# Context attention stream: where norm roots and maxima are computed, and where the shared PSUM bank is used

### What does this kernel compute?

```python
x = x + L0_xcond(layernorm(x), ctx, ctx, tau, delta, Wq, bq, Wk, bk, Wv, bv, Wo, bo)
x = x + L0_ffn(layernorm(x), ...)     # cap = 0: layernorm(layernorm(x)) * ln_g + ln_b
x = x + L1_xcond(layernorm(x), ctx, ctx, tau, delta, ...)
...

def xcond(q, k, v, tau, delta, ...):   # B 4, L = S = 512, H = 16 heads of E = 16
    qh, kh, vh = (heads of q @ Wq.T + bq, k @ Wk.T + bk, v @ Wv.T + bv)
    scores = einsum('blhe,bshe->bhls', qh, kh) * tau + delta
    a = softmax(scores / sqrt(E))
    return einsum('bhls,bshd->blhd', a, vh) @ Wo.T + bo
```

### Which lines change?

GpSimd takes over the norm roots and the split of the maxima from VectorE, as chains of single operations (its chain for a root has 15 operations and more around it, where VectorE fused two into one). VectorE keeps the statistics. The elementwise operations of GpSimd over 1024 columns become two over 512. The slots of the uses of the shared bank move: most now lie on units u with u mod 4 = 1, which have neither a score nor a value. The first half of `k` moves from slot -56 to -17, behind both halves of `q` (-32 and -23, before -33 and -9), the second half from -12 to -6, and the values' projection from -25 and -6 to 8.5 and 15.9, after the job's first unit.

```diff
@@ slots
-            for n, slot in enumerate((-122, -120)):
-                order.put(at + slot + 0.5, "stat1", j, n)
-            for n in range(8):
-                order.put(at - 118 + 2.5 * n + 0.5, "root1", j, n)
-            order.put(at - 98, "lift", j)
-            order.put(at - 97, "gain", j)
+            for n in range(2):
+                order.put(at - 116 + 3 * n + 0.5, "stat1", j, n)
+            order.put(at - 110, "root1", j)
+            order.put(at - 104, "lift", j)
+            order.put(at - 103, "gain", j)
         if b == 0:
-            order.put(at - 60, "fold", j)
...
-        for n in range(4):
-            order.put(at - 80 + 3 * n + 0.5, "root", j, n)
-        order.put(at - 66, "apply", j)
-        order.put(at - 64, "bias", j)
-        for c, (k_at, n_at, q_at, v_at) in enumerate(((-56, -43, -33, -25), (-12, -40, -9, -6))):
+            order.put(at - (117.1 if j else 60), "fold", j)
+        for n in range(2):
+            order.put(at - 84 + 3 * n + 0.5, "stat", j, n)
+        order.put(at - 78, "root", j)
+        order.put(at - 70, "apply", j)
+        order.put(at - 69, "bias", j)
+        k_slots = ((-58, -57), (-55, -54)) if j == 0 else ((-17.1, -16.1), (-6.3, -5.3))
+        for c, (k_at, n_at, q_at, v_at) in enumerate(zip(k_slots, (-43, -39.5), ((-32.5, -31.5), (-23.5, -22.5)),
+                                                         (8.5, 15.9))):
...
-            order.put(at + HG * NT * (g + 1) + 2.1, "turn", j, g)
-            order.put(at + LAG + 7 + 16 * g + 13.3, "select", j, g)
+            order.put(at + HG * NT * (g + 1) + 2.9, "turn", j, g)
+            order.put(at + LAG + 21 + 16 * g, "select", j, g)
...
-        for c in range(DC):
-            order.put(at + LAG + 45 + 32 * c + 0.3, "back", j, c)
-            order.put(at + (106, 112)[c] + 0.3, "outp", j, c)
+        for c, (b_at, o_at) in enumerate(((69, 117), (101, 119.3))):
+            order.put(at + b_at, "back", j, c)
+            order.put(at + o_at, "outp", j, c)
@@ vector engine: newton() and the root and root1 steps go, and
-                elif kind == "split_max":
-                    dve.wait_ge(k["maxed"], upto("max", j, HG * NT * (n + 1) - 1))
...
-                    link(v.tensor_scalar(k["mp"][:, :, 0, :], k["mx"][:, u % 2], -1.0, None, ALU.mult))
-                    v.scalar_tensor_tensor(k["mp"][:, :, 1, :], k["mx"][:, u % 2], -1.0, k["mp"][:, :, 0, :], ALU.mult,
-                                           ALU.subtract).then_inc(k["maxdone"], 1)
@@ gpsimd
+            def root(out):
+
+                link(g.tensor_scalar(k["half"][:], k["var"][:], EPS, None, ALU.add))
+                link(g.tensor_scalar(out.bitcast(I32), k["half"][:].bitcast(I32), -0.5, float(0x5F3759DF), ALU.mult,
+                                     ALU.add))
+                link(g.tensor_scalar(k["half"][:], k["half"][:], -0.5, None, ALU.mult))
+                for _ in range(3):
+                    link(g.tensor_tensor(k["scr"][:], out, out, ALU.mult))
+                    link(g.tensor_tensor(k["scr"][:], k["scr"][:], k["half"][:], ALU.mult))
+                    link(g.tensor_scalar(k["scr"][:], k["scr"][:], 1.5, None, ALU.add))
+                    link(g.tensor_tensor(out, k["scr"][:], out, ALU.mult))
...
+                if kind == "root":
+                    pool.wait_ge(k["stated"], j + 1)
+                    if j:
+                        pool.wait_ge(k["applied"], upto("apply", j - 1))
+                    link(g.tensor_copy(k["var"][:], k["mv"][:, :, 1]))
+                    root(k["rs"][:])
+                    link(g.tensor_tensor(k["shift"][:], k["mv"][:, :, 0], k["rs"][:], ALU.mult))
+                    g.tensor_scalar(k["shift"][:], k["shift"][:], -1.0, None, ALU.mult).then_inc(k["rooted"], 1)
+                elif kind == "root1":
...
+                elif kind == "split_max":
+                    u = order.number[(kind, j, n)]
+                    pool.wait_ge(k["maxed"], upto("max", j, HG * NT * (n + 1) - 1))
+                    if u:
+                        pool.wait_ge(k["turned"], u)
+                    link(g.tensor_scalar(k["mp"][:, :, 0, :], k["mx"][:, u % 2], -1.0, None, ALU.mult))
+                    link(g.tensor_tensor(k["mp"][:, :, 1, :], k["mx"][:, u % 2], k["mp"][:, :, 0, :], ALU.add))
+                    g.tensor_scalar(k["mp"][:, :, 1, :], k["mp"][:, :, 1, :], -1.0, None, ALU.mult)\
+                        .then_inc(k["maxdone"], 1)
```

More of the change, by code:

```diff
@@ L1473, in close, with before @@
         return self
+    def before(self, kind, *step):
+        at = self.steps.index(step)
+        return sum(s[0] == kind for s in self.steps[:at])
     def upto(self, kind, job=0, n=0):
@@ L1498, in context_attention_phase @@
         if l > 0:
-            for n, slot in enumerate((-122, -120)):
-                order.put(at + slot + 0.5, "stat1", j, n)
-            for n in range(8):
-                order.put(at - 118 + 2.5 * n + 0.5, "root1", j, n)
-            order.put(at - 98, "lift", j)
-            order.put(at - 97, "gain", j)
-        if b == 0:
-            order.put(at - 60, "fold", j)
-        for n, slot in enumerate((-84, -82)):
-            order.put(at + slot + 0.5, "stat", j, n)
-        for n in range(4):
-            order.put(at - 80 + 3 * n + 0.5, "root", j, n)
-        order.put(at - 66, "apply", j)
-        order.put(at - 64, "bias", j)
-        for c, (k_at, n_at, q_at, v_at) in enumerate(((-56, -43, -33, -25), (-12, -40, -9, -6))):
+            for n in range(2):
[3 more added lines that the diff above has]
+            order.put(at - 103, "gain", j)
+        if b == 0:
+            order.put(at - (117.1 if j else 60), "fold", j)
[7 more added lines that the diff above has]
+                                                         (8.5, 15.9))):
             order.put(at + n_at, "turn_n", j, c)
-            for kind, slot in (("k", k_at), ("q", q_at)):
+            for kind, slots in (("k", k_at), ("q", q_at)):
                 for i in range(DC):
[L1517 to L1520, removed]
+                    order.put(at + slots[i], kind + "mul", j, DC * c + i)
+                for n, name in enumerate(("out", "split", "rows")):
+                    order.put(at + slots[-1] + 0.2 + 0.1 * n, kind + name, j, c)
             order.put(at + v_at, "v", j, c)
@@ L1531, in context_attention_phase @@
             order.put(at + LAG + 7 + 4 * v + 0.2, "value", j, v)
-        for c in range(DC):
-            order.put(at + LAG + 45 + 32 * c + 0.3, "back", j, c)
-            order.put(at + (106, 112)[c] + 0.3, "outp", j, c)
+        for c, (b_at, o_at) in enumerate(((69, 117), (101, 119.3))):
+            order.put(at + b_at, "back", j, c)
+            order.put(at + o_at, "outp", j, c)
     order.close()
     STEPS, upto = order.steps, order.upto
-    sems = ("step gstep fixed rooted1 lifted gained rooted applied biased turned_n nt_out folded fold_out "
+    sems = ("step gstep stated stated1 fixed rooted1 lifted gained rooted applied biased turned_n nt_out folded fold_out "
             "kmul kout ksplit krest krow0 krow1 qmul qout qsplit qrest qrow0 qrow1 vmul vout "
@@ L1829, in _ @@
             link(v.tensor_scalar(k["tq"][:], m.tau[:], 0.25, None, ALU.mult))
[L1831 to L1841, removed]
             for kind, j, n in STEPS:
@@ L1847, in _ @@
                         dve.wait_ge(k["added"], upto("outp", j - B, DC - 1))
+                        dve.wait_ge(k["rooted"], order.before("root", kind, j, n))
                     elif n == 0 and l:
@@ L1851, in _ @@
                         dve.wait_ge(*m.x_in[b])
+                        if j:
+                            dve.wait_ge(k["rooted"], j)
                     for t in (2 * n, 2 * n + 1):
@@ L1854, in _ @@
                     link(ins)
[L1855 to L1879, removed]
+                    if n == 1:
+                        for t in range(NT):
+                            ins = v.bn_aggr(k["mv"][:, t, :], k["st"][:, t, :])
+                        ins.then_inc(k["stated" if kind == "stat" else "stated1"], 1)
                 elif kind == "fold":
@@ L1894, in _ @@
                         .then_inc(k["maxed"], 1)
-                elif kind == "split_max":
-                    dve.wait_ge(k["maxed"], upto("max", j, HG * NT * (n + 1) - 1))
-                    u = order.number[(kind, j, n)]
-                    if u:
-                        dve.wait_ge(k["turned"], u)
-                    link(v.tensor_scalar(k["mp"][:, :, 0, :], k["mx"][:, u % 2], -1.0, None, ALU.mult))
-                    v.scalar_tensor_tensor(k["mp"][:, :, 1, :], k["mx"][:, u % 2], -1.0, k["mp"][:, :, 0, :], ALU.mult,
-                                           ALU.subtract).then_inc(k["maxdone"], 1)
                 elif kind == "select":
@@ L1939, in over @@
                 def over(ap):
-                    return ap.unsqueeze(1).to_broadcast([P, NT, D])
-                if kind == "gain":
```

(31 more changed lines are left out.)

### What did one profiled run look like?

One profiled execution on the slowest core, in us unless ns is written; L12 is line 12 of the kernel. 1 busy time (PEld: TensorE's weight loads), 2 busy tenths in 40 slices (PEclk: granted clock), 3 DMA queues, 4 the chain that ended last, 5 costly groups with the idle time before them and its releaser, 6 DMA issues. The chain is left out here.

```text
span 2531.6 us, 25699 instructions
## 1 busy us (share of the span) xinstructions
PE 1878.7 (74%) x8310; PEld 1099.7 (43%) x8310; DVE 1196.3 (47%) x3710; ACT 703.9 (28%) x1052; POOL 469.1 (19%) x587
## 2 busy tenths in 40 slices
PE   6888888889988669755966596619999943333994
PEld 3232333233345325523542354217888842222773
DVE  4668778866645455545555554630101135552011
ACT  2465555555610131123112211302222210000220
POOL 3322322231000120022003101233112011112302
PEclk8999999999989678867977797759999975555997
DMA  5542232223021401150105021306565521112442
GB/s 157 62 61 39 39 45 33 39 39 52 1 61 57 52 15 58 31 53 28 56 22 51 28 69 23 37 14 218 179 199 190 172 69 34 34 33 82 151 132 77
DMA packets 175092, 176.64 MB, mean 70 GB/s; under 512 B 24038, under 2 KB 163179, under 8 KB 174959
## 3 DMA queue, kind: packets, MB, share of 16 engines
q1 hardware_dynamic: 163087, 157.37, 27.6%
q0 software_dynamic: 9440, 15.28, 2.3%
q10 hardware_dynamic: 2432, 2.36, 0.3%
HBM read 120.68 MB, written 15.07 MB: 54 GB/s over the span
## 5 line engine op out<-in xcount | busy, mean ns | idle before, releaser
L1892 DVE TENSOR_REDUCE ctxat_mx<-banks 128x1 f32<-128x512 f32 x512 | 335.1, 687 | 143.5 <-PE banks L1640 141.1
L1810 ACT ACTIVATE ctxat_probs<-banks 128x1024 f32<-128x1024 f32 x256 | 260.8, 1024 | 176.8 <-PE banks L1661 155.5
L1094 PE MATMUL banks<-mx_w,mx_hidden 128*128 128x256 f32 (+1 forms) x1120 | 251.2, 382 | 4.0 <-ACT mx_hidden L1107 1.2
L1082 PE MATMUL banks<-mx_xt,mx_w 128*128 128x256 f32 (+1 forms) x992 | 239.4, 400 | 9.1 <-DMA mx_b<-in_m_b 9.1
L1107 ACT ACTIVATE mx_hidden<-banks,mx_b 128x256 f32<-128x256 f32 (+1 forms) x248 | 121.0, 488 | 442.7 <-PE banks L1082 442.7
L1640 PE MATMUL banks<-ctxat_ks,ctxat_qs 99*128 99x512 bf16 x512 | 192.3, 393 | 60.1 <-DVE ctxat_mx L1892 57.0
L1094 PEld LDWEIGHTS banks<-mx_w,mx_hidden 128*128 128x128 f32 (+1 forms) x1120 | 202.8, 184 | 46.1 <-ACT mx_hidden L1107 10.1
L121 PE MATMUL banks<-ident,n 128*128 128x128 f32 x160 | 39.4, 428 | 237.9 <-DVE n L112 237.9
L1082 PEld LDWEIGHTS banks<-mx_xt,mx_w 128*128 128x128 f32 x992 | 191.4, 194 | 52.3 <-issue 14.4
L1661 PE MATMUL banks<-ctxat_qs,ctxat_ks 101*128 101x512 bf16 x512 | 156.0, 386 | 0.9 <-ACT ctxat_probs L1810 0.7
L1640 PEld LDWEIGHTS banks<-ctxat_ks,ctxat_qs 99*128 99x128 bf16 x512 | 49.7, 97 | 246.0 <-DVE ctxat_mx L1892 186.7
(11 more groups left out here) (424 smaller groups left out, 2866.4 us busy)
## 6 DMA issues: line engine op xcount, KB each, us to landing
mx_w<-in_m_w SPq DMA_DIRECT2D x62, 1024.0 KB, 7.0
ctxat_ks<-ctxat_kp SPq DMA_DIRECT2D x96, 128.0 KB
ctxat_qs<-ctxat_qp SPq DMA_DIRECT2D x96, 128.0 KB, 5.7
results<-mx_res SPq DMA_DIRECT2D x62, 128.0 KB, 1.7
cmix_wg<-in_gate_w SPq DMA_DIRECT2D x60, 128.0 KB, 2.2
cmix_wu<-in_up_w SPq DMA_DIRECT2D x60, 128.0 KB, 2.4
cmix_wd<-in_down_w SPq DMA_DIRECT2D x60, 128.0 KB, 2.4
at_ks<-at_kp SPq DMA_DIRECT2D x48, 128.0 KB, 5.4
```

The costliest lines, as they stand in the source:

```text
L1082: ins = nc.tensor.matmul(m.ps[:, 2 + n % 4, 0:rows], k["w1"][:, i % 2, c, f * P:(f + 1) * P], k["xt"][:, i % 2, c, :], start=(c == 0), sto ...
L1094: ins = nc.tensor.matmul(m.ps[0:tiles[t], 6 + u % 2, 0:D], k["hidden"][:, i % 2, f, starts[t]:starts[t] + tiles[t]], k["w2"][:, i % 2, f, ...
L1810: nc.scalar.activation(k["probs"][:, u % 4, :, :], m.ps[:, at:at + 2, :], ACT.Exp)\
L1892: v.tensor_reduce(k["mx"][:, g % 2, n // HG % NT, n % HG:n % HG + 1], m.ps[:, u % 2, :], AX_X, ALU.max)\
```

### How fast was the old version?

| what | value |
|---|---|
| median of 3 runs | 2526.7 us (2526.32 to 2527.8) |
| profiled execution: time, span | 2533.14 us, 2531.6 us |
| engines over the span: PE, DVE, ACT, POOL busy | 1878.7, 1196.3, 703.9, 469.1 us |
| mean granted TensorE clock of the span | 0.848 |
| maxima (L1892): start of the first and the last | 70.9 us, 683.6 us |
| stretch 60 to 740 us: PE, DVE, ACT, POOL busy | 582.04, 467.69, 362.95, 154.32 us |
| granted TensorE clock in the slices from 100 to 700 us | 0.96 to 1.00 |
| root chain on DVE in that stretch, sum of L1834 to L1837, L1839 to L1841, L1859, L1866, L1873, L1874, L1877 | about 45 us |

### Did it help?

New time over old: 1.0193, so slower.

The kernel after takes 2575.9 us (median of 4 runs, 2569.9 to 2579.06) against 2526.51 us for the kernel before: 1.0193 times the time, 95% interval 1.0177 to 1.0210, so about 49 us slower. The profiled execution took 2569.9 us, its span is 2568.3 us.

What follows compares the result with a forecast made beforehand. It took the stream to be TensorE (busy 582 of 680 us) and VectorE passing two banks to and fro, VectorE's lumps holding TensorE up. 50 us gained less 20 lost gave 30 less, 2497 us, range 2455 to 2532.

Steps and rivals of the forecast that it cites:

- each of seven job boundaries loses 3 us: At the job boundaries, late rows of k delay its next split and the split maxima: 3 us each, 20 us together.
- 13 us of sending and landing: Before a boundary, twelve issues for q and k, then about 5.5 us to land, against ten units of 1.2 us.
- the strongest way to a slower kernel: Rows, split and turned maxima wait in a row: 9 us per boundary, 63 us lost, 2545 us; all slower outcomes 0.21.
- 45 us of gain: Gain still counted in the slower case of 9 us per boundary, set against 63 us lost, giving 2545 us.
- 40 us of TensorE's waits for maxima come back: In the stream, some 75 us of work leave VectorE, returning 40 of TensorE's 57.0 us idle before first score tiles.
- 10 more come from the new slots of the shared bank: Waits behind the shared bank shrink some 10 us, its uses now lying where no score or value asks for TensorE.
- 24.4 us that the forecast counted for this operation: Part of the split of the maxima on VectorE (24.4 + 5.6 us), counted in some 75 us of work leaving VectorE.

### Why was the forecast wrong?

The main cause of the loss is the place of the first half of `k`: the kernel after sends it late and behind the second half of `q`, on one queue that keeps its order. There the parts of `k` were ready 5.7 us before their first send, and TensorE stood 3.6 us for them at the boundary into the fifth job. Moving this half alone back ahead of `q`, in the kernel after, brought the time from 1.0193 to 0.9986 of before, 52 us. The reverse agrees: in the kernel before, the first half of `k` late and behind `q` cost 31 us by itself. Both runs moved the projection and the split of this half along with its send; how much its late slot would cost without `q` ahead of it was not measured.

Forecast: each of seven job boundaries loses 3 us, 20 us together. This step failed in its size, not in its mechanism: the measured loss is 52 / 7 = 7.5 us for a boundary by the ratios. Between the two traced executions the stream from the first to the last maximum shortens from 649.1 to 603.3 us, 6.5 us for a boundary. The forecast compared 13 us of sending and landing with ten units of 1.2 us, and added a little for what stands behind. At the boundary into the fifth job the trace has three parts. From the first send of `q` to the landing of `k` are 15.6 us rather than 13, and TensorE has work for 12.0 us of them, so it waits 3.6 us for the rows. Then it waits 4.5 us for the split maxima, because GpSimd, released only by the same rows, first does 3.8 us of splitting `k` and 2.5 us of bias. And it works at a granted clock of 0.50, which followed the first stop and lasted from 404 to 412 us; the forecast had no term for that. The Trainium skill, page "TensorE: Matmul & The Clock Gate", section "What's actually happening", calls the throttled clock the default and activity what releases it; the rows agree: 1.00 until 404 us, 0.50 behind the first stop and through the second, 1.00 again from 416 us. With the split of the maxima back on VectorE alone, the kernel after took 32 us less, so the second stop is a large part of the boundary's price. The parts do not simply add: late rows without the second stop cost 20 us in the kernel after and 31 us in the kernel before. The forecast named this chain as the strongest way to a slower kernel, at 9 us for a boundary, and gave all slower outcomes together a chance of 0.21. Even at that price it came only to 2545 us, because it still counted on 45 us of gain.

Forecast: 40 us of TensorE's waits for maxima come back because some 75 us of work leave VectorE. This step failed outright. VectorE did become 83 us less busy, but with roots and splits on GpSimd, and every use of the shared bank where it was before, the time was 1.0010 of before (0.9998 to 1.0022). TensorE's waits for maxima did fall, from 57.0 to 29.2 us (28 us rather than 40), but its waits for ScalarE's exponentials and copies rose by 24 us. The forecast put at nothing what the moved work makes late elsewhere. The trace shows two such places in ScalarE's list: 12.5 us of TensorE's new waits follow four norm steps that wait 2.6 us each for GpSimd's two roots in a row, and 9.8 us follow six norm steps whose slot the change moved ahead of a copy that TensorE needs. That these two undo the gain is read from the trace; no run took them away alone.

Forecast: 10 more come from the new slots of the shared bank. The size was roughly right: with the first half of `k` back ahead of `q`, and in the first job the second half of `k` behind `q`, the kernel took 2511.07 us, and with the old slots of the bank 2525.62 us on the same chip. That is 15 us, or 17 us by the ratios (0.9944 and 1.0010). Its reason holds: TensorE's waits behind the bank, for ScalarE's copies of `q` and VectorE's sums into `x`, fell from 24.4 us (11.2, 10.1 and 3.1) to 1.9 us. That the size fits is in part luck, because two things that it did not know of nearly cancel: the waits for ScalarE's exponentials and output copies fell too, from 25.5 to 13.1 us, and 11.7 us of waiting for split maxima came.

Not foreseen: the start. In the first job the second half of `k` was also put ahead of `q`, and the first maximum starts at 79.8 us instead of 70.9 us. Mending that too gave another 8 to 11 us, and a kernel at 0.9944 of before.

By the ratios the way from before to after is this: GpSimd's part 1.0010, with the new slots 0.9944, with the late start 0.9986, with the late half of `k` 1.0193.

### What carries over to other kernels?

Moving a step within a list that an in-order queue or engine walks through also moves everything behind it: for every move, look for the step just ahead of it that waits longest, and for who stands behind. Work given to an idle engine joins that engine's waits, however short the work is. Before counting the waits for one engine as gain, look at who waits for the results of the work that moves, and what stands behind them in their lists.

### What did the runs show of the hardware?

A stop of 3.6 us was followed by the granted clock at 0.50 from 404 to 412 us while work went on. With the first half of `k` back ahead of `q`, all waits of TensorE in the stream fell from 117.0 to 78.5 us, 5.5 us for each of seven boundaries, and the busy time of its three largest groups of matmuls from 506.2 to 493.9 us, 1.8 us for each; the matmuls of the score tiles took 398 ns rather than 409 ns in the mean. The lower clock is the likely reason for this second part.

GpSimd was hardly slower than VectorE at operations this small: a 128x4 product of two inputs took 199 ns against 162 ns. The Trainium skill, page "GPSIMD Engine Reference", section "Engine selection", tells about a factor of 2 for two inputs; at this size the trace shows 1.2. GpSimd's chain for two roots in a row is long by its number of linked operations: 36 of them took 10.3 us, from 340.81 to 351.09 us.

The first operation of the split took 762 ns in the mean on VectorE in the kernel before, but 175 ns in the median: nine of the 32 took 2.1 to 2.3 us. Each of the nine began 0.1 to 0.3 us after an operation of GpSimd on two inputs over 1024 columns, and ended with it within 0.1 us, so it looks held for as long as GpSimd ran. One of the nine:

```profile
335.12 2.36 POOL L1945 TENSOR_TENSOR n<-n,ln_g 128x1024 f32<-128x1024 f32 x1 [19.22 <-ACT n L1754]
335.38 2.12 DVE L1900 TENSOR_SCALAR ctxat_mp<-ctxat_mx 128x16 bf16<-128x16 f32 x1
```

So most of the 24.4 us that the forecast counted for this operation was time beside GpSimd, not work of its own; at the median, 32 of them are 5.6 us. The 512 maxima, which VectorE reads from PSUM, were not stretched: all took 676 to 693 ns. No run changed GpSimd's operations alone.
